# Half of a sum over heads moved from VectorE to TensorE, k and v laid out with the head last, and sixteen block ticks in the last scan group of a fused two-layer kernel

## The chip, the cores and the metric

The kernel runs on one core of one Trainium2 chip. The metric is the device time of one execution in microseconds; the comparison is between medians of several executions. Profiles are of one execution each, whose own time is given beside its span.

## The reference, cut to what matters

The input is 16 sequences of 256 tokens with 128 channels, 4,096 tokens in all. Two layers follow each other. Each adds an attention-like part and a mixture of experts (8 experts, 2 for each token, hidden size 512) to its normalised input. In layer 0 the attention-like part is a selective scan with 16 states per channel. In layer 1 it is an attention inside each token, over 16 heads of 8 channels:

```python
sK = softmax(swapaxes(K, -1, -2), axis=-1)      # over the heads
tran_V = einsum('bldh,blhe->blde', sK, V)       # per token: 8x8, summed over 16 heads
out = einsum('blhd,blde->blhe', softmax(Q, axis=-1), tran_V)
```

## The kernel before, in words

The tokens are 32 tiles of 128, in 8 groups of 4 tiles (TG). Every engine has its own program written out by hand; semaphores tie the programs together.

**Blocks and ticks.** The experts of a layer work on 72 blocks of 128 gathered rows. A tick is one step of the pipeline over the blocks, written into each engine's program at the same logical place. At tick T, GpSimd fetches the rows of block T+4 (L472) and sends the results of block T-6 (L478). TensorE transposes the blocks T and T+1 if T is even (block_turn, L800), runs the first expert layer for block T-2 (block_up, L812 to L820) and the second for block T-4 (block_down, L831 and L834). ScalarE copies the transposed rows (L606) and computes the Gelu (L614). The copy of a finished block T-5 out of PSUM into `res` is VectorE's in layer 0 (L1169) and ScalarE's in layer 1 (L621); block_down of the next block waits for it. Seven more ticks drain the pipeline.

**Layer 0.** A scan group has 16 steps n, one for each state. In a step TensorE spreads a row (L775) and adds a weighed product into `py` (y_sum, L789), three steps late. VectorE multiplies (L1180) and scans (L1188). GpSimd weighs the scan's result (L492), which is the last thing that it does in the step. The table TICKS gives the last group 11 ticks, 61 to 71, which `tick_at` spreads over its 16 steps; ticks 72 to 78 follow behind the last step. Then VectorE adds the scan's output to `x` (L1205, L1211), SyncE waits for every send and for that addition, and loads the results back (L394), which VectorE adds to `x` (combine, L1092).

**Layer 1.** A head group g takes 9 ticks on TensorE, whose tick counter i runs from 0 to 8. Behind tick i=1 stands head_products, the products for q, k and v of four tiles (L924) into the four banks of `pb`. ScalarE copies v out behind its tick 2 (L695) and runs two exponentials behind its tick 4 (L700), for which VectorE must have subtracted the maxima (L1309, L1312). VectorE has no ticks in this layer. It runs head_softmax(g), in which each of four tiles has a multiply k times v into `product` (L1327) and a sum over the 16 heads into `raw` (L1328), and then head_out(g), which first multiplies the sums by 1/sum(k) (L1335, this releases `pb` through the semaphore s_tran to the next head_products) and then forms and sums four more products (L1350, L1343). At its end all results of the blocks come back and combine runs again.

The names `q_`, `k_`, `v_`, `t_` are rows of the tile `work`, `raw` is the second half of `t_`, and `product` lies in the tile `decay`.

Of the kernel before, what the change touches and what calls it, by code (L numbers as in the profile page):

```python
# [21 lines left out]
P = 128  # L22
# [20 lines left out]
SUMLAG = 3  # L43
FETCHED = 3
BPG = 9
DRAIN = 7
BACK = 4
FR = 3
# [7 lines left out]
CHUNKS = PAIRS // CHUNK  # L56
POOL_HIGH = (1, 4, 6)
assert BLOCKS >= 2 * TILES + NE - 1 and all(sum(t) == BLOCKS for t in TICKS) and BLOCKS % XR == 0 and XR % 2 == 0 and BLOCKS % RR == 0


class Steps:
# [18 lines left out]
def build(nc, a, out):  # L80
    ctx = ExitStack()
    with ctx:
# [127 lines left out]
        s_xf, s_gb = sem("s_xf"), sem("s_gb")  # L210
        s_xg = sem("s_xg")
        s_qkv, s_v = sem("s_qkv"), sem("s_v")
        s_qks, s_qke = sem("s_qks"), sem("s_qke")
        s_tran = sem("s_tran")
        block = ctx.enter_context(nc.Block())
# [84 lines left out]

        def tick_at(g, n):

            first = LATE if g == 1 else 0
            here = ticks_of(0, g)
            for i, tick in enumerate(here):
                if n == first + (2 * i + 1) * (NS - first) // (2 * len(here)):
                    return tick
            return None
# [91 lines left out]
        def _(e):  # L400
# [45 lines left out]
            for l in range(2):  # L446
                if l == 1:
                    for g in range(0, GROUPS):
                        e.wait_ge(s_xn, g + (GROUPS + 1))
                        e.tensor_tensor(x_all[:, group(g)], x_all[:, group(g)], work_all[:, group(g)],  # L450
                                        ALU.add).then_inc(s_add, 1)
                    for g in range(0, GROUPS):
                        rows_low(1, g)

                e.wait_ge(s_slot, l + 1)
                for c in POOL_HIGH if l else range(CHUNKS):
                    if l or c >= 2:
                        e.wait_ge(s_inv, l * CHUNKS + c - 1)
                    highs(e, c).then_inc(s_high1, 1)

                def indices_in(l):

                    for k in range(2):
                        e.wait_ge(s_rout[k], 16 * (GROUPS // 2) * (l + 1))
                    e.wait_ge(s_idx, l + 1)

                def fetch(b):

                    at = l * BLOCKS + b
                    if at >= XR:  # L470
                        e.wait_ge(s_xr, (at - XR) // 2 + 1)
                    e.indirect_dma_start(xrow[:, b % XR, :], None, rows_dram[l],  # L472
                                         bass.IndirectOffsetOnAxis(row_of[:, b:b + 1], 0)).then_inc(s_row[b % XR], 16)

                def send(b):

                    e.wait_ge(s_res, l * BLOCKS + b + 1)
                    e.indirect_dma_start(res_dram[l], bass.IndirectOffsetOnAxis(pair_of[:, b:b + 1], 0),  # L478
                                         res[:, b % RR, :], None, bounds_check=NRES - 1,
                                         oob_is_err=False).then_inc(s_sent[b % RR], 16)  # L480

                def blocks_tick(tick):
                    if tick + AHEAD < BLOCKS:
                        fetch(tick + AHEAD)
                    if (b := block_at(tick, DOWN + 2)) is not None:
                        send(b)

                def weigh(at):

                    e.wait_ge(s_c[at % CR], 16 * (at // CR + 1))  # L490
                    e.wait_ge(s_scan, at + 1 + NS)
                    e.tensor_tensor(product_row(at), product_row(at), c_row(at), ALU.mult).then_inc(s_prod, 1)  # L492

                for at in range(NS, GROUPS * NS) if l == 0 else ():
                    if at == NS + FETCHED:
                        indices_in(0)
                        for b in range(AHEAD):
                            fetch(b)
                    if (tick := tick_at(at // NS, at % NS)) is not None:
                        blocks_tick(tick)  # L500
                    weigh(at)
                if l == 1:
                    indices_in(1)
                    for b in range(AHEAD):
                        fetch(b)
                for tick in range(BLOCKS + DRAIN) if l else range(BLOCKS, BLOCKS + DRAIN):
                    blocks_tick(tick)


# [1 line left out]
        def _(e):  # L511
# [119 lines left out]
            def scan_group(g, due):  # L631

                for n in range(NS):
                    if (tick := tick_at(g, n)) is not None:
                        blocks_tick(0, tick)
                    if n % WINDOW == 0 and 0 < g * NS + n <= (GROUPS - 1) * NS:
                        due.extend(range(g * NS + n - WINDOW, g * NS + n))
                    if due and (tick is None or tick % 2 == 0):
                        for at in due:
                            decay_of(at // NS + 1, at % NS)  # L640
                        due.clear()
                        if g > 0:
                            table_for(ACT.Gelu)
                if g == GROUPS - 1:
                    for tick in range(BLOCKS, BLOCKS + DRAIN):
                        blocks_tick(0, tick)

            e.wait_ge(s_wlo, 2 * NE)
# [43 lines left out]

            def v_out(g):
                e.wait_ge(s_qkv, g + 2)
                e.copy(work[:, 2, :].rearrange("p (t c) -> p t c", t=TG), pb[:, :, 2 * D:3 * D]).then_inc(s_v, 1)  # L695

            def head_exps(g):
                for k in range(2):
# [25 lines left out]
        def _(e):  # L724
# [139 lines left out]
            def scan_group(g, expert):  # L864
# [23 lines left out]
                if g == GROUPS - 1:  # L888
                    for n in range(NS - SUMLAG, NS):
                        y_sum(g, n)  # L890
                    for tick in range(BLOCKS, BLOCKS + DRAIN):
                        blocks_tick(0, tick, expert)
                    to_tokens(g)

# [25 lines left out]
            def head_products(g):  # L920
# [3 lines left out]
                    ins = e.matmul(pb[:, t, 0:3 * D], xTg[:, t * P:(t + 1) * P], wqkv[:, :], start=True, stop=True)  # L924
                ins.then_inc(s_qkv, 1)

            def head_group(g, expert):
                for i, tick in enumerate(ticks_of(1, g)):
                    blocks_tick(1, tick, expert)
                    if i == 1:  # L930
                        head_products(g)

            for c in range(CHUNKS):
                invert(1, c)
# [9 lines left out]
        def _(e):  # L944
# [268 lines left out]
            def scan_group(g):  # L1213
# [20 lines left out]
                    begin_scan(g + 1)  # L1234
                if g == GROUPS - 1:
                    skip_in(g)
                    for tick in range(BLOCKS, BLOCKS + DRAIN):
                        blocks_tick(0, tick)
                    end_scan(g)

# [60 lines left out]
            def head_softmax(g, i):  # L1301
# [3 lines left out]
                if i == 4:  # L1305
# [3 lines left out]
                    e.tensor_tensor(q_.rearrange("p (t h d) -> p t h d", t=TG, d=HD), psq,  # L1309
                                    qmax.rearrange("p (t h) -> p t h", t=TG).unsqueeze(3).to_broadcast(  # L1310
                                        [P, TG, HEADS, HD]), ALU.subtract).then_inc(s_qks, 1)
                    e.tensor_tensor(k_.rearrange("p (t h d) -> p t h d", t=TG, d=HD),  # L1312
                                    pb[:, :, D:2 * D].rearrange("p t (h d) -> p t h d", d=HD),
                                    kmax.rearrange("p (t d) -> p t d", t=TG).unsqueeze(2).to_broadcast(
                                        [P, TG, HEADS, HD]), ALU.subtract).then_inc(s_qks, 1)
                if i == 5:
                    e.wait_ge(s_qke, g * 2 + 2)
                    e.tensor_reduce(qsum, q_.rearrange("p (c d) -> p c d", d=HD), AX_X, ALU.add)
                    st.seq(e.tensor_reduce(ksum.rearrange("p (t d) -> p t d", t=TG),
                                           k_.rearrange("p (t h d) -> p t d h", t=TG, d=HD), AX_X, ALU.add))  # L1320
                    e.reciprocal(qsum, qsum)
                    st.seq(e.reciprocal(ksum, ksum))
                for t in {5: (0, 1), 6: (2, 3)}.get(i, ()):
                    heads_last = product[:, 0, t, :].rearrange("p (d c h) -> p d c h", d=HD, c=HD)
                    kt = k_[:, t * D:(t + 1) * D].rearrange("p (h d) -> p h d", d=HD).unsqueeze(3).to_broadcast(full)
                    vt = v_[:, t * D:(t + 1) * D].rearrange("p (h d) -> p h d", d=HD).unsqueeze(2).to_broadcast(full)
                    st.seq(e.tensor_tensor(heads_last.rearrange("p d c h -> p h d c"), kt, vt, ALU.mult))  # L1327
                    st.done(e.tensor_reduce(raw[:, t * HD * HD:(t + 1) * HD * HD].rearrange("p (d c) -> p d c", c=HD),  # L1328
                                            heads_last, AX_X, ALU.add))

            def head_out(g, i):

                if i == 0:
                    st.wait()
                    e.tensor_tensor(t_[:, 0:TG * HD * HD].rearrange("p (t c d) -> p t d c", t=TG, d=HD),  # L1335
                                    raw.rearrange("p (t d c) -> p t d c", t=TG, d=HD),
                                    ksum.rearrange("p (t d) -> p t d", t=TG).unsqueeze(3).to_broadcast(
                                        [P, TG, HD, HD]), ALU.mult).then_inc(s_tran, 1)
                    e.wait_ge(s_tran, g + 2)
                t = i - 1  # L1340
                if 0 <= t < TG:
# [66 lines left out]
```

## Time and profile before

| | |
|---|---|
| median of 3 runs | 905.4 us (904.91 to 907.34) |
| the profiled execution | 908.13 us, span 906.1 us |
| mean granted TensorE clock | 0.83 of full speed |
| busy, share of the span | VectorE 79%, TensorE matmul 71%, GpSimd 63%, ScalarE 46% |

The profiled execution lies 2.7 us over the median and 2.0 us over its own span. A busy share is an average over stages with different limits, so the two stages that the change touches are read one by one.

### The profile page before, as it was taken

The page shows a single profiled execution, that of the slowest core. Times are in us where ns is not written, and L with a number is a line of the kernel's source. Part 1 is how long each engine was busy: PE and PEld are TensorE (multiplying, and loading weights), DVE is VectorE, ACT ScalarE, POOL GpSimd, SP SyncE. Part 2 cuts the span into 40 slices and gives each one's busy share as a digit, 9 for nine tenths or more (in the row PEclk, how much of TensorE's full clock was granted, in tenths as well). Part 3 has the DMA queues.
Part 4 walks back from the last instruction along what each step waited for, and adds up shares of the span by engine and source line. Part 5 has one row for each costly group of instructions (what it writes and reads, how often), then busy time and mean ns, then how long its engine had stood idle before and what let it go on. Part 6 is the DMA issues. An engine that isn't in the chain of part 4 may idle for free.

```text
span 906.1 us, 15596 instructions
## 1 busy us (share of the span) xinstructions
PE 647.0 (71%) x4469; PEld 437.0 (48%) x4469; DVE 714.0 (79%) x1413; ACT 421.0 (46%) x692; POOL 571.9 (63%) x554
## 2 busy tenths in 40 slices
PE   0788037589999999999999105712889888988860
PEld 0333012246565666566566104712668666867650
DVE  4788899988776767766664387595599999999998
ACT  2566632347874847565722009300544545445520
POOL 1344168589888888888888105325677767866640
PEclk9855557889999999999999655555899999988985
DMA  6412322344444443433442420300111111111118
GB/s 184 153 53 71 118 81 83 91 127 134 122 115 116 122 121 119 116 115 122 119 122 72 135 66 1 93 1 6 42 37 40 42 34 40 43 39 38 37 42 250
DMA packets 68923, 78.40 MB, mean 87 GB/s; under 512 B 10608, under 2 KB 43862, under 8 KB 68848
## 3 DMA queue, kind: packets, MB, share of 16 engines
q1 hardware_dynamic: 55408, 57.46, 21.5%
q0 software_dynamic: 9216, 17.85, 7.1%
q10 hardware_dynamic: 4224, 2.10, 0.8%
q8 instruction: 46, 0.75, 0.3%
q14 instruction: 29, 0.24, 0.1%
HBM read 62.43 MB, written 15.99 MB: 87 GB/s over the span
## 4 chain that ended last, share of the span: by engine, by line
DVE 43%; POOL 20%; PE 16%; issue 11%; ACT 5%; DMA 2%; SPq 2%; POOLq 0%; DVEq 0%; ACTq 0%
POOL work L492 10%; DVE decay L1327 6%; POOL xrow L472 5%; DVE work L1343 4%; DVE work L1328 4%; DVE decay L1350 4%; DVE work L1188 4%; DVE x L1092 4%; POOL results L478 3%; PE po L834 3%; PE pb L789 3%; DVE arena L988 2%; POOL arena L284 2%; PE po L739 1%; ACT work L661 1%
## 5 line engine op out<-in xcount | busy, mean ns | idle before, releaser
L478 POOL DMA_INDIRECT results<-res,pair_of x144 | 166.8, 1159 | 78.4 <-ACT res L621 36.4
L472 POOL DMA_INDIRECT xrow<-rows,row_of x144 | 152.4, 1058 | 42.3 <-issue 26.8
L834 PE MATMUL po<-w2f,arena 128*128 x1152 | 172.9, 296 | 0.1
L1188 DVE TENSOR_TENSOR_SCAN work<-decay,pb 128x512 f32<-128x512 f32 x128 | 155.2, 1212 | 18.8 <-PE pb L789 17.6
L789 PE MATMUL pb<-work,idf 128*128 128x512 f32 x256 | 142.5, 646 | 12.3 <-POOL work L492 10.4
L834 PEld LDWEIGHTS po<-w2f,arena 128*128 128x128 f32 x1152 | 147.6, 200 | 3.3 <-issue 0.3
L614 ACT ACTIVATE arena<-ph 128x512 f32<-128x512 f32 x144 | 86.1, 598 | 127.2 <-PE ph L820 126.0
L818 PE MATMUL ph<-xrT,w1h 128*128 128x128 f16 x576 | 115.5, 225 | 0.1
L820 PE MATMUL ph<-xrT,w1l 128*128 128x128 f16 x576 | 114.6, 223 | 0.0
L819 PE MATMUL ph<-xrT,w1h 128*128 128x128 f16 x576 | 114.4, 223 | 0.0
L598 ACT ACTIVATE decay<-big,avec 128x510 f32<-128x510 f32 x128 | 83.0, 709 | 47.9 <-DVE work L1188 47.6
L1180 DVE TENSOR_TENSOR pb<-work,pb 128x512 f32<-128x512 f32 x128 | 86.5, 682 | 12.1 <-PE pb L775 11.7
L606 ACT COPY xrT<-px 128x512 f16<-128x512 f16 x72 | 42.2, 586 | 113.2 <-PE px L800 113.0
L284 POOL TENSOR_SCALAR arena<-count_h,mask 128x72 bf16<-128x72 bf16 x88 | 54.1, 617 | 57.2 <-DVE eid L1070 39.0
L492 POOL TENSOR_TENSOR work<-work 128x512 f32<-128x512 f32 x56 | 72.1, 1298 | 8.4 <-DVE work L1188 8.1
L775 PE MATMUL pb<-parts,pick 96*128 96x512 bf16 x128 | 51.8, 408 | 30.5 <-DVE work L1188 21.2
L492 POOL TENSOR_TENSOR work<-work,c_ring 128x512 f32<-128x512 f32 x56 | 71.7, 1299 | 1.6 <-DVE work L1188 1.4
L789 PEld LDWEIGHTS pb<-work,idf 128*128 128x128 f32 x256 | 46.7, 201 | 48.4 <-POOL work L492 36.9
L1169 DVE COPY res<-po 128x128 f32<-128x128 f32 x72 | 20.7, 288 | 62.4 <-PE po L834 62.3
L818 PEld LDWEIGHTS ph<-xrT,w1h 128*128 x576 | 57.1, 99 | 15.7 <-issue 3.6
L819 PEld LDWEIGHTS ph<-xrT,w1h 128*128 x576 | 57.8, 100 | 12.1 <-issue 1.8
L1327 DVE TENSOR_TENSOR decay<-work 128x1024 f32<-128x1024 f32 x32 | 60.6, 1893 | 0.3
(207 smaller groups left out, 1200.2 us busy)
## 6 DMA issues: line engine op xcount, KB each, us to landing
work<-c_rows SPq DMA_DIRECT2D x64, 256.0 KB, 3.2
c_ring<-c_rows SPq DMA_DIRECT2D x64, 256.0 KB, 3.3
decay<-in_w SPq DMA_DIRECT2D x16, 256.0 KB, 2.9
w2f<-in_w SPq DMA_DIRECT2D x8, 512.0 KB, 6.7
rows<-rows SPq DMA_DIRECT2D x16, 256.0 KB, 2.2
decay<-results SPq DMA_DIRECT2D x16, 256.0 KB, 4.1
big<-results SPq DMA_DIRECT2D x16, 256.0 KB, 4.7
xrow<-rows,row_of POOLq DMA_INDIRECT x144, 3.2
```

The source lines that it names most:

```text
L472: e.indirect_dma_start(xrow[:, b % XR, :], None, rows_dram[l], bass.IndirectOffsetOnAxis(row_of[:, b:b + 1], 0)).then_inc(s_row[b % XR], 16)
L478: e.indirect_dma_start(res_dram[l], bass.IndirectOffsetOnAxis(pair_of[:, b:b + 1], 0), res[:, b % RR, :], None, bounds_check=NRES - 1, oob ...
L492: e.tensor_tensor(product_row(at), product_row(at), c_row(at), ALU.mult).then_inc(s_prod, 1)
L614: e.activation(hid_f[:, b % FR, :], ph[:, b % 2, :], ACT.Gelu).then_inc(s_gelu, 1)
L789: e.matmul(py, idf[:, :], product_row(g * NS + n), start=(n == 0), stop=(n == NS - 1))\
L818: e.matmul(o, w1h[:, w], xh, start=False, stop=False)
L819: e.matmul(o, w1h[:, w], xl, start=False, stop=False)
L820: ins = e.matmul(o, w1l[:, w], xh, start=False, stop=(c == HC - 1))
L834: ins = e.matmul(o, hid_f[:, b % FR, c * P:(c + 1) * P], w2f[:, bass.ds(en * HID + (l * NE * HID + c * D), D)], start=False, stop=(c == HC ...
L1180: e.tensor_tensor(pb[:, at % 3, :], dx, pb[:, at % 3, :], ALU.mult).then_inc(s_bx, 1)
L1188: e.tensor_tensor_scan(product_row(at), decay[:, n, :], pb[:, at % 3, :], 0.0, ALU.mult, ALU.add).then_inc(s_scan, 1)
L1327: st.seq(e.tensor_tensor(heads_last.rearrange("p d c h -> p h d c"), kt, vt, ALU.mult))
```

## The change

Three things are changed.

1. In the last scan group of layer 0 each of the 16 steps has a tick: ticks 61 to 76 instead of 61 to 71. Behind the last step stand 2 ticks (77 and 78) instead of 7.
2. In layer 1, k and v lie in `work` with the head as last index. ScalarE's copy of v and VectorE's subtraction for k read PSUM with a step of 8 elements and write in order. The multiply k times v then reads and writes in order. Before, it wrote with a step of 16 elements (64 bytes). The sum of the exponentials of k reads in order.
3. The sum over heads of tiles 2 and 3 is taken from VectorE. Their products are formed first; TensorE adds them up in PSUM with 16 matmuls against the identity `idf` (head_sum), one for each head, behind tick i=7 of the group. Each moves 2 x 64 fp32 columns, which lie 16 elements (64 bytes) apart. VectorE's multiply by 1/sum(k) is split into two halves, and the second reads PSUM and waits for the semaphore s_tsum.

```diff
+SUMMED = 7
+CLOSE = sum(TICKS[0][:-1]) + NS
         def tick_at(g, n):
+            if g == GROUPS - 1:
+                return CLOSE - NS + n
@@ all four engines
-                    for tick in range(BLOCKS, BLOCKS + DRAIN):
+                    for tick in range(CLOSE, BLOCKS + DRAIN):
@@ v_out, ScalarE
-                e.copy(work[:, 2, :].rearrange("p (t c) -> p t c", t=TG), pb[:, :, 2 * D:3 * D]).then_inc(s_v, 1)
+                e.copy(work[:, 2, :].rearrange("p (t c h) -> p t c h", t=TG, c=HD),
+                       pb[:, :, 2 * D:3 * D].rearrange("p t (h c) -> p t c h", c=HD)).then_inc(s_v, 1)
@@ TensorE
+            def head_sum(g):
+                e.wait_ge(s_p1, g + 1)
+                heads = product[:, 0, 2:TG, :].rearrange("p t (c h) -> p t c h", h=HEADS)
+                for h in range(HEADS):
+                    ins = e.matmul(pb[:, 0, 0:2 * HD * HD].rearrange("p (t c) -> p t c", t=2), idf[:, :],
+                                   heads[:, :, :, h], start=(h == 0), stop=(h == HEADS - 1))
+                ins.then_inc(s_tsum, 1)
                     if i == 1:
                         head_products(g)
+                    if i == SUMMED:
+                        head_sum(g)
@@ head_softmax, VectorE
-                for t in {5: (0, 1), 6: (2, 3)}.get(i, ()):
+                for t in {5: (2, 3), 6: (0, 1)}.get(i, ()):
-                    st.seq(e.tensor_tensor(heads_last.rearrange("p d c h -> p h d c"), kt, vt, ALU.mult))
-                    st.done(e.tensor_reduce(raw[:, t * HD * HD:(t + 1) * HD * HD].rearrange("p (d c) -> p d c", c=HD),
-                                            heads_last, AX_X, ALU.add))
+                    ins = e.tensor_tensor(heads_last, kt, vt, ALU.mult)
+                    if t == TG - 1:
+                        ins.then_inc(s_p1, 1)
+                    if t < 2:
+                        st.seq(ins)
+                        st.done(e.tensor_reduce(raw[:, t * HD * HD:(t + 1) * HD * HD].rearrange("p (d c) -> p d c", c=HD),
+                                                heads_last, AX_X, ALU.add))
@@ head_out, VectorE
+                    half = TG * HD * HD // 2
+                    for at, sums in ((0, raw[:, 0:half]), (half, pb[:, 0, 0:half])):
+                        if at:
+                            e.wait_ge(s_tsum, g + 1)
+                        ins = e.tensor_tensor(t_[:, at:at + half].rearrange("p (t c d) -> p t d c", t=2, d=HD),
```

On TensorE, at the end of tick i=7 and the start of tick i=8 of a head group, the program now reads as below (`decay` is the tile in which `product` lies; L842 is the second expert layer, L834 before).

```order
L842 MATMUL po<-w2f,arena 128x128
L940 MATMUL pb<-decay,idf 128x128 [waits s_p1]
L940 MATMUL pb<-decay,idf 128x128 x15
L808 MATMUL px<-idh,xrow 128x128 [waits s_xrout,s_row5,s_row4]
```

The rows of L940 are new; before, the last L834 was followed at once by the next tick.

On VectorE, the sums and multiplies of one head group before, from the reciprocals to the first product of head_out:

```order
L1322 RECIPROCAL work<-work 128x32
L1327 TENSOR_TENSOR decay<-work 128x16x64
L1328 TENSOR_REDUCE work<-decay 128x64
L1327 TENSOR_TENSOR decay<-work 128x16x64
L1328 TENSOR_REDUCE work<-decay 128x64
L1327 TENSOR_TENSOR decay<-work 128x16x64
L1328 TENSOR_REDUCE work<-decay 128x64
L1327 TENSOR_TENSOR decay<-work 128x16x64
L1328 TENSOR_REDUCE work<-decay 128x64
L1335 TENSOR_TENSOR work<-work 128x4x8x8
L1350 TENSOR_TENSOR decay<-work 128x1024
```

and of the change:

```order
L1339 RECIPROCAL work<-work 128x32
L1345 TENSOR_TENSOR decay<-work 128x1024 x3
L1350 TENSOR_REDUCE work<-decay 128x64
L1345 TENSOR_TENSOR decay<-work 128x1024
L1350 TENSOR_REDUCE work<-decay 128x64
L1361 TENSOR_TENSOR work<-work 128x2x8x8
L1361 TENSOR_TENSOR work<-pb,work 128x2x8x8
L1377 TENSOR_TENSOR decay<-work 128x1024
```

Two of four reductions are gone, the multiplies of tiles 2 and 3 stand first, and the second half of the old L1335 reads `pb`.

On GpSimd, the end of layer 0's last scan group before (L478 sends a block's results, L492 weighs one step):

```order
L492 TENSOR_TENSOR work<-work 128x512
L478 DMA results<-res,pair_of 8192x128
L492 TENSOR_TENSOR work<-work 128x512
L492 TENSOR_TENSOR work<-work,c_ring 128x512
L478 DMA results<-res,pair_of 8192x128
L492 TENSOR_TENSOR work<-work,c_ring 128x512
L478 DMA results<-res,pair_of 8192x128 x6
```

and of the change (L485 sends, L499 weighs):

```order
L485 DMA results<-res,pair_of 8192x128
L499 TENSOR_TENSOR work<-work 128x512
L485 DMA results<-res,pair_of 8192x128
L499 TENSOR_TENSOR work<-work,c_ring 128x512
L485 DMA results<-res,pair_of 8192x128
L499 TENSOR_TENSOR work<-work,c_ring 128x512
L485 DMA results<-res,pair_of 8192x128
```

Five of the six sends that stood behind the last weighing now stand ahead of it.

## Rows read from the trace of the kernel before

**Rows 1.** The page's first line: span and instructions.

```profile
span 906.1 us, 15596 instructions
```

**Rows 2.** Chain that ended last, layer 1's end: start, length, what.

```profile
881.48 5.40 DMA big<-results
886.97 1.15 DVE x L1092 x4
```

**Rows 3.** Waits of TensorE, 645 to 853 us: total, times, longest.

```profile
PE po L831 <- ACT res L621: 22.9, 7, 3.9
```

**Rows 4.** VectorE's groups, 600 to 906 us: busy us, mean ns | idle.

```profile
L1327 DVE TENSOR_TENSOR decay<-work 128x1024 f32<-128x1024 f32 x32 | 60.6, 1893 | 0.3
L1350 DVE TENSOR_TENSOR decay<-work 128x1024 f32<-128x1024 f32 x32 | 39.6, 1238 | 0.3
L1328 DVE TENSOR_REDUCE work<-decay 128x64 f32<-128x1024 f32 x32 | 39.0, 1220 | 1.1
...
L1319 DVE TENSOR_REDUCE work<-work 128x32 f32<-128x512 f32 x8 | 8.5, 1065 | 0.0
...
L1309 DVE TENSOR_TENSOR work<-pb,work 128x512 f32<-128x512 f32 x8 | 5.5, 691 | 0.3
...
L1308 DVE TENSOR_REDUCE work<-pb 128x32 f32<-128x512 f32 x8 | 5.4, 681 | 0.0
...
L1335 DVE TENSOR_TENSOR work<-work 128x256 f32<-128x256 f32 x8 | 5.0, 624 | 0.3
```

**Rows 5.** TensorE's timeline, one head group: start us, length us, engine, line.

```profile
693.92 2.75 PE L924 MATMUL pb<-parts,work 128*128 128x384 f32 x8
696.51 0.39 PE L800 MATMUL px<-idh,xrow 128*128 128x128 f16 x4
...
697.62 0.22 PE L831 MATMUL po<-b_parts,chosen 128*128 128x128 f16 x1
698.62 0.38 PE L812 MATMUL ph<-chosen,b_parts 128*128 x1
...
700.51 0.39 PE L800 MATMUL px<-idh,xrow 128*128 128x128 f16 x4
...
703.63 0.39 PE L812 MATMUL ph<-chosen,b_parts 128*128 x1
...
708.19 0.29 PE L831 MATMUL po<-b_parts,chosen 128*128 128x128 f16 x1 [3.27 <-ACT res L621]
...
714.82 0.39 PE L800 MATMUL px<-idh,xrow 128*128 128x128 f16 x4
...
717.98 0.39 PE L812 MATMUL ph<-chosen,b_parts 128*128 x1 [0.18 <-issue]
...
720.32 0.39 PE L800 MATMUL px<-idh,xrow 128*128 128x128 f16 x4
```

**Rows 6.** TensorE's timeline, products of head groups 1 and 7.

```profile
663.51 2.85 PE L924 MATMUL pb<-parts,work 128*128 128x384 f32 x8
...
844.21 2.75 PE L924 MATMUL pb<-parts,work 128*128 128x384 f32 x8
```

**Rows 7.** GpSimd's timeline in layer 0's last scan group.

```profile
450.26 1.00 POOL L472 DMA_INDIRECT xrow<-rows,row_of  x1 [0.16 <-issue]
...
472.87 1.00 POOL L472 DMA_INDIRECT xrow<-rows,row_of  x1 [0.16 <-DVE work L1188]
474.18 1.02 POOL L478 DMA_INDIRECT results<-res,pair_of  x1 [0.30 <-issue]
...
476.66 1.01 POOL L472 DMA_INDIRECT xrow<-rows,row_of  x1 [0.16 <-issue]
...
491.34 1.28 POOL L492 TENSOR_TENSOR work<-work,c_ring 128x512 f32<-128x512 f32 x1
```

**Rows 8.** VectorE's timeline behind the last scan step.

```profile
493.85 0.75 DVE L1205 SCALAR_TENSOR_TENSOR work<-xT,cols,pb 128x512 f32<-128x512 f32 x1 [4.69 <-PE pb L789]
...
503.16 0.69 DVE L1211 TENSOR_TENSOR x<-x,pb 128x512 f32<-128x512 f32 x1
```

**Rows 9.** Chain that ended last, at layer 0's end.

```profile
503.79 2.37 DMA results<-res,pair_of
```

More of the change, by code:

```diff
@@ L212, in build @@
         s_qkv, s_v = sem("s_qkv"), sem("s_v")
+        s_p1, s_tsum = sem("s_p1"), sem("s_tsum")
         s_qks, s_qke = sem("s_qks"), sem("s_qke")
@@ L505, in _ @@
                         fetch(b)
-                for tick in range(BLOCKS + DRAIN) if l else range(BLOCKS, BLOCKS + DRAIN):
+                for tick in range(BLOCKS + DRAIN) if l else range(CLOSE, BLOCKS + DRAIN):
                     blocks_tick(tick)
@@ L890, in scan_group @@
                         y_sum(g, n)
-                    for tick in range(BLOCKS, BLOCKS + DRAIN):
+                    for tick in range(CLOSE, BLOCKS + DRAIN):
                         blocks_tick(0, tick, expert)
@@ L1236, in scan_group @@
                     skip_in(g)
-                    for tick in range(BLOCKS, BLOCKS + DRAIN):
+                    for tick in range(CLOSE, BLOCKS + DRAIN):
                         blocks_tick(0, tick)
@@ L1311, in head_softmax @@
                                         [P, TG, HEADS, HD]), ALU.subtract).then_inc(s_qks, 1)
[L1312 to L1315, printed above, removed]
+                    e.tensor_tensor(k_.rearrange("p (t d h) -> p t d h", t=TG, d=HD), psk,
+                                    kmax.rearrange("p (t d) -> p t d", t=TG).unsqueeze(3).to_broadcast(
+                                        [P, TG, HD, HEADS]), ALU.subtract).then_inc(s_qks, 1)
                 if i == 5:
@@ L1318, in head_softmax @@
                     e.tensor_reduce(qsum, q_.rearrange("p (c d) -> p c d", d=HD), AX_X, ALU.add)
-                    st.seq(e.tensor_reduce(ksum.rearrange("p (t d) -> p t d", t=TG),
-                                           k_.rearrange("p (t h d) -> p t d h", t=TG, d=HD), AX_X, ALU.add))
+                    st.seq(e.tensor_reduce(ksum, k_.rearrange("p (c h) -> p c h", h=HEADS), AX_X, ALU.add))
                     e.reciprocal(qsum, qsum)
                     st.seq(e.reciprocal(ksum, ksum))
-                for t in {5: (0, 1), 6: (2, 3)}.get(i, ()):
+                for t in {5: (2, 3), 6: (0, 1)}.get(i, ()):
                     heads_last = product[:, 0, t, :].rearrange("p (d c h) -> p d c h", d=HD, c=HD)
-                    kt = k_[:, t * D:(t + 1) * D].rearrange("p (h d) -> p h d", d=HD).unsqueeze(3).to_broadcast(full)
-                    vt = v_[:, t * D:(t + 1) * D].rearrange("p (h d) -> p h d", d=HD).unsqueeze(2).to_broadcast(full)
-                    st.seq(e.tensor_tensor(heads_last.rearrange("p d c h -> p h d c"), kt, vt, ALU.mult))
-                    st.done(e.tensor_reduce(raw[:, t * HD * HD:(t + 1) * HD * HD].rearrange("p (d c) -> p d c", c=HD),
-                                            heads_last, AX_X, ALU.add))
+                    last = [P, HD, HD, HEADS]
+                    kt = k_[:, t * D:(t + 1) * D].rearrange("p (d h) -> p d h", d=HD).unsqueeze(2).to_broadcast(last)
+                    vt = v_[:, t * D:(t + 1) * D].rearrange("p (c h) -> p c h", c=HD).unsqueeze(1).to_broadcast(last)
+                    ins = e.tensor_tensor(heads_last, kt, vt, ALU.mult)
[5 more added lines that the diff above has]
+                                                heads_last, AX_X, ALU.add))
             def head_out(g, i):
@@ L1334, in head_out @@
                     st.wait()
[L1335 to L1338, printed above, removed]
+                    half = TG * HD * HD // 2
[3 more added lines that the diff above has]
+                        ins = e.tensor_tensor(t_[:, at:at + half].rearrange("p (t c d) -> p t d c", t=2, d=HD),
+                                              sums.rearrange("p (t d c) -> p t d c", t=2, d=HD),
+                                              ksum[:, at // HD:(at + half) // HD].rearrange("p (t d) -> p t d", t=2)
+                                              .unsqueeze(3).to_broadcast([P, 2, HD, HD]), ALU.mult)
+                    ins.then_inc(s_tran, 1)
                     e.wait_ge(s_tran, g + 2)
```

## The prediction, on record before the changed kernel ran

> **What bounds the kernel now.** I read the page's span first, 906.1 us [rows 1], then the chain of waits, and then the two stages that the change touches.
>
> In layer 0's last scan group GpSimd is the bound. The reader is to see that its instructions follow each other with 0.16 to 0.30 us between them, and that these gaps are issue or a scan that came just late [rows 7]. Behind the last weighing, which ends at 491.34 + 1.28 = 492.6 us, six sends are left; the last one starts at 503.79 us and lands 2.37 us later, at 506.16 us [rows 9]. SyncE loads the results back from there. VectorE's last addition ends earlier, at 503.16 + 0.69 = 503.9 us [rows 8].
>
> In layer 1 VectorE is the bound, and TensorE follows it. In each head group TensorE stands still once, for 3 to 4 us, because ScalarE is held in its exponentials by VectorE and so copies no block out: seven such waits sum to 22.9 us [rows 3], and the one of group 2 took 3.27 us [rows 5]. TensorE's six periods from the products of group 1 to those of group 7 last (844.21 - 663.51) / 6 = 30.1 us each [rows 6]. At the end the block results come last: the load of `big` ends the wait of VectorE's combine at 886.97 us [rows 2]. So a delay of TensorE's last block moves the end by as much, and an earlier end of VectorE alone moves nothing.
>
> **VectorE in layer 1.** The multiply L1327 writes with a step of 64 bytes and takes 1893 ns for 1024 elements; L1350, of the same size, writes in order and takes 1238 ns [rows 4]. The changed multiply is of the second kind. Four save 4 x 0.655 = 2.6 us a group. Two reductions of 1.22 us go: 2.4 us. The reduction for the sum of k takes 1065 ns now, reading with a step of 32 bytes in SBUF; L1308, as large, with the same step but from PSUM, takes 681 ns [rows 4]. In order it should take as little: 0.4 us. L1335 at 624 ns becomes two halves of some 0.4 us (half of its elements each, with the fixed part of an instruction twice, an estimate): 0.2 us more. The subtraction for k reads PSUM with a step, which cost L1308 nothing; I price it at nothing, between 0 and 0.4 us. VectorE drops from some 30 to about 25 us a group. ScalarE's copy of v may grow by as much as its reduction on VectorE does from SBUF, 0.4 us; VectorE is then still busy with the group before, which hides it.
>
> **TensorE in layer 1 without its stall.** In group 2 a tick with a turn takes 703.63 - 700.51 = 3.12 us or 717.98 - 714.82 = 3.16, and one without 720.32 - 717.98 = 2.34 [rows 5]. The two ticks behind the products take only 700.51 - 696.51 = 4.00 us together instead of 5.48: while the array worked on the products, the queue filled up, and the next 1.48 us of issue were hidden. From the products to the first slow tick pass 700.51 - 693.92 = 6.59 us. With seven more ticks, of which four have a turn, a period without a stall is 6.59 + 4 x 3.14 + 3 x 2.34 = 26.2 us. Every other group has one turn less (-0.8), so the mean is 25.8 us. That is 4.3 us less than now: this is all the room that the new work has.
>
> **The price X of head_sum.** It is 16 fp32 matmuls of 128 columns, each run as two passes like those of L834, so 32 passes.
> - Lower bound, columns 4 bytes apart: from L831 at 697.62 to the next tick at 698.62 pass 1.00 us [rows 5], of which some 0.06 is L831 (an estimate from its share); eight passes in 0.94 us are 118 ns each. X = 32 x 0.118 = 3.8 us.
> - Upper bound, columns 64 bytes apart, each at the pace at which VectorE handles elements that far apart in SBUF. In order, 512 more elements cost 1238 - 691 = 547 ns, or 1.07 ns each. The step adds (1893 - 1238) / 1024 = 0.64 ns on a write, and (1065 - 681) / 512 = 0.75 ns on a read [rows 4]. That is 1.71 to 1.82 ns an element, so 219 to 233 ns a pass of 128. X = 7.0 to 7.5 us.
>
> No row shows TensorE reading with such a step. I take 7.0 us: a contiguous pass already takes 118 / 128 = 0.92 ns a column, so a column each 1.7 ns would be the slower of the two, and both kinds of access on VectorE, reads and writes, come to nearly the same time.
>
> A rule of the Trainium skill bears on this (SBUF — State Buffer, the box on cachelines in "Door 1: The DMA port swizzle"): the memory has lines of 16 bytes, an access that goes to a new line each time pays a penalty, and for fp32 the step that is still free ends at 4 elements. By VectorE's rows the trace agrees. The page gives no figure for TensorE; by its rule the sum comes out at the upper bound, without it at the lower.
>
> **The sum for layer 1.** Behind head_sum the queue is full again, so it gives 1.5 us back, as the products do. I allow 0.3 us a group for what stays of the wait for ScalarE (0 to 0.6, an estimate: both exponentials still follow VectorE's subtraction). The first group pays X - 1.5, since it had no such stall. The seven others pay 25.8 + X - 1.5 + 0.3 - 30.1 = X - 5.5 each. Together: 8X - 40. With X = 7.0 that is +16.0 us; with 3.8 it is -9.6.
>
> The wait for s_p1 costs nothing. From the end of one head_sum VectorE needs 0.8 us for its two halves, 4 x (1.24 + 1.22) + 1.4 = 11.2 us for the rest of head_out, 4 x 0.69 = 2.8 us up to the second subtraction, some 2.4 us until both exponentials and ScalarE's table are through, 2.3 us for sums and reciprocals and 2 x 1.24 = 2.5 us for two products, 22 us in all (from rows of its kind [rows 4]; the 2.4 and 2.3 are estimates). TensorE comes to the next head_sum after 31.6 - 7.0 = 24.6 us. The wait for s_tsum is where VectorE's 5 us go: it stands idle for TensorE, with the rest of head_out behind it, which releases the next products only three ticks later.
>
> **Layer 0's last group.** On GpSimd a step with fetch, send and weighing takes 476.66 - 472.87 = 3.79 us, and one without the fetch 476.66 - 474.18 = 2.48 us [rows 7]. The group starts at 450.26 us. Fetches end with tick 67, so there are 7 steps of the first kind and 9 of the second: 26.5 + 22.3 = 48.8, and the last weighing ends at 499.1 us instead of 492.6. The one send behind it starts at 499.3 and lands at 501.7. VectorE's addition follows too: L1205 ends 2.0 us behind the last weighing today (494.6 - 492.6) [rows 8]; with a transpose of 0.5 and the addition of 0.7 it ends at 502.3 us. So the load starts at 502.3 instead of 506.2: -3.9 us, all on the path. If TensorE, which has as much to do in these steps, holds GpSimd up, it is -2.5. I take -3.6.
>
> **Result.** 905.4 + 16.0 - 3.6 = 917.8 us. The profiled execution would be 908.1 + 12.4 = 920.5, since it lies 2.7 us over the median.
>
> **Rivals.**
> - *TensorE reads the columns at its usual pace* (X = 3.8 us). For it: its reads are its own, and rows of VectorE prove nothing about them. Against it: 1.7 ns an element on both sides of VectorE looks like the memory, not the engine. Time: 905.4 - 9.6 - 3.6 = 892.2 us; by its own terms 887 to 898. It decides below X = (40 + 3.6) / 8 = 5.45 us, or 170 ns a pass. Chance 0.30.
> - *A part of the penalty*, X near 5.5 us: 903 to 909 us. Nothing in the rows asks for it. Chance 0.08.
> - *A new wait beside the price*: VectorE's second half waits for TensorE, the products wait for VectorE, and ScalarE's two exponentials move behind TensorE's tick, so 1.5 us more a group, 12 us in all, on top of X = 7.0: 930 us. Against it: three ticks, over 7 us, lie between head_sum and the products, and VectorE needs 1 us to release them. Chance 0.04.
> - *The forecast*, X of 6.7 to 7.5 us: 912 to 923 us. Chance 0.58.
>
> **How the numbers follow.** A measurement of this kernel tells 0.3%, 2.7 us, from no change. Slower: 0.58 + 0.04 and a part of the middle case. Faster: 0.30 and a part of it. The range reaches from the middle of the first rival to the upper end of the forecast, 891 to 923.
>
> **What would show it.** TensorE's 32 passes of head_sum: 219 ns apart and the group 7.0 us long (right), or 118 ns (wrong, and then the kernel is faster). The products of groups 1 and 7 lie 6 x 31.6 us apart. The new multiply takes 1.24 us. VectorE waits 5 to 6 us a group in front of the half that reads `pb`, and TensorE's wait of 3 us at L831 is gone. In layer 0 the last weighing ends some 6.5 us later and the load starts some 4 us earlier.

## The result and the profile after

The changed kernel takes 922.1 us in the median of 8 runs (920.45 to 926.06), and the kernel before 906.0 us in the median of its 8 runs of the same series. The ratio is 1.018, with a 95% interval of 1.016 to 1.020: slower by 1.8%. Forecast were 917.8 us and a range of 891 to 923, so the time lies 4.3 us over the forecast and 0.9 us under the upper end of the range. The profiled execution took 920.73 us with a span of 919.0 us; the forecast for it was 920.5. That this fits better than the median is luck: the forecast took it to lie 2.7 us over the median, and it lies 1.4 us under it.

The page of the changed kernel says where the bound went. Its columns are as before.

```profile
span 919.0 us, 16100 instructions
...
PE 41%; DVE 19%; POOL 17%; issue 12%; ACT 6%; DMA 2%; SPq 2%; POOLq 0%; DVEq 0%; ACTq 0%
```

The chain that ended last now runs through TensorE for 41% of the span; before, that was VectorE's place, with 43%. The new matmuls are what it waits for. TensorE's timeline in head groups 0 to 2, and the products of group 7 (start us, length us, engine, line):

```profile
649.45 7.13 PE L940 MATMUL pb<-decay,idf 128*128 128x128 f32 x32
656.40 0.40 PE L808 MATMUL px<-idh,xrow 128*128 128x128 f16 x4
...
663.25 2.75 PE L932 MATMUL pb<-parts,work 128*128 128x384 f32 x8
...
704.35 0.39 PE L820 MATMUL ph<-chosen,b_parts 128*128 x1
706.44 0.23 PE L839 MATMUL po<-b_parts,chosen 128*128 128x128 f16 x1 [0.89 <-ACT res L628]
...
854.36 2.75 PE L932 MATMUL pb<-parts,work 128*128 128x384 f32 x8
```

From its start to the start of the next instruction head_sum fills 656.40 - 649.45 = 6.95 us, or 217 ns for each of 32 passes. (The length in its row, 7.13 us, holds the end of the last pass too, which overlaps with what follows; below, times of head_sum are taken from start to start.) The forecast was 219 ns a pass, and the measured one is nearly twice the 112 ns that a pass over neighbouring columns takes (e1 below). The products of groups 1 and 7 lie (854.36 - 663.25) / 6 = 31.85 us a group apart, against 30.1 [rows 6]. TensorE's long wait at the second expert layer [rows 3] has shrunk to 0.89 us here. The granted clock from 640 to 860 us was 1.00, against 0.91 to 0.94 in the stretches of the kernel before, so the price of head_sum is not a matter of the clock.

VectorE's groups from 600 to 920 us (busy us, mean ns, idle before them and who ended it), which answer to [rows 4]:

```profile
L1345 DVE TENSOR_TENSOR decay<-work 128x1024 f32<-128x1024 f32 x32 | 38.1, 1232 | 0.3
L1350 DVE TENSOR_REDUCE work<-decay 128x64 f32<-128x1024 f32 x16 | 19.5, 1220 | 0.5
...
L1336 DVE TENSOR_REDUCE work<-work 128x64 f32<-128x512 f32 x8 | 5.5, 686 | 27.1 <-ACT work L708 27.1
...
L1337 DVE TENSOR_REDUCE work<-work 128x32 f32<-128x512 f32 x8 | 5.4, 676 | 0.0
...
L1361 DVE TENSOR_TENSOR work<-work 128x128 f32<-128x128 f32 x8 | 3.2, 396 | 0.3
L1361 DVE TENSOR_TENSOR work<-pb,work 128x128 f32<-128x128 f32 x8 | 3.1, 388 | 35.2 <-PE pb L940 35.2
```

The multiply writes in order and fell from 1893 to 1232 ns, the reduction for the sum of k from 1065 to 676 ns, and 16 of 32 sums over heads are gone. All that VectorE saved it now waits: 35.2 us in front of the half that reads `pb`, and 27.1 us, against 6.4 us before, in front of the sums that need ScalarE's exponentials.

Who waited for whom in layer 1, from 645 to 870 us (total, times, longest):

```profile
DVE work L1361 <- PE pb L940: 30.7, 7, 4.5
DVE work L1336 <- ACT work L708: 25.6, 7, 3.7
...
PE po L839 <- ACT res L628: 5.2, 7, 0.9
```

The 22.9 us in seven waits of TensorE [rows 3] have become 5.2 us. The stall that was to make room for the new work is indeed used up; the work is simply longer than the room.

In layer 0, GpSimd's timeline in the last scan group answers to [rows 7]:

```profile
448.52 1.01 POOL L479 DMA_INDIRECT xrow<-rows,row_of  x1 [0.16 <-issue]
...
495.90 1.27 POOL L499 TENSOR_TENSOR work<-work,c_ring 128x512 f32<-128x512 f32 x1
497.34 1.00 POOL L485 DMA_INDIRECT results<-res,pair_of  x1 [0.17 <-issue]
```

and the chain behind the last weighing is:

```profile
497.23 2.02 PE pb L797 x2
...
499.27 0.76 DVE work L1224
...
500.07 1.13 PE pb L869 x4
...
501.22 0.70 DVE x L1230
...
503.33 0.43 SPq L401
```

From the group's start to the last weighing's end pass 497.17 - 448.52 = 48.65 us (forecast 48.8, before 42.4). One send is left behind it instead of six. The load starts at 503.33 us; in the profile before it started at 507.63. Of these 4.3 us only 2.6 were won behind the group's start: the group began 450.26 - 448.52 = 1.74 us earlier already.

### The profile page after: what moved, and what is told of

Read it like the earlier page. It is cut to its first block, busy times and chain, and to the rows that moved or that the text cites. A ratio compares the mean times of both kernels' runs of the same rounds, so it can differ in the third digit from the quotient of the medians.

```text
span 919.0 us, 16100 instructions
## 1 busy us (share of the span) xinstructions
PE 683.8 (74%) x4725; PEld 473.7 (52%) x4725; DVE 670.4 (73%) x1405; ACT 419.4 (46%) x692; POOL 572.3 (62%) x554
## 4 chain that ended last, share of the span: by engine, by line
PE 41%; DVE 19%; POOL 17%; issue 12%; ACT 6%; DMA 2%; SPq 2%; POOLq 0%; DVEq 0%; ACTq 0%
PE po L842 9%; POOL work L499 8%; PE pb L940 6%; POOL xrow L479 4%; PE pb L797 4%; DVE x L1111 4%; DVE work L1207 3%; POOL results L485 3%; PE ph L826 3%; PE ph L820 3%; PE pb L932 2%; PE ph L828 2%; PE ph L827 2%; PE po L747 2%; DVE arena L1007 2%
## 5 line engine op out<-in xcount | busy, mean ns | idle before, releaser
L485 POOL DMA_INDIRECT results<-res,pair_of x144 | 161.0, 1118 | 92.9 <-ACT res L628 56.5
L479 POOL DMA_INDIRECT xrow<-rows,row_of x144 | 158.5, 1100 | 41.4 <-issue 28.8
L842 PE MATMUL po<-w2f,arena 128*128 x1152 | 163.9, 285 | 0.0
L797 PE MATMUL pb<-work,idf 128*128 128x512 f32 x256 | 145.4, 657 | 13.3 <-POOL work L499 11.2
L621 ACT ACTIVATE arena<-ph 128x512 f32<-128x512 f32 x144 | 86.2, 598 | 138.8 <-PE ph L828 137.8
L842 PEld LDWEIGHTS po<-w2f,arena 128*128 128x128 f32 x1152 | 139.6, 191 | 2.7 <-issue 0.3
L826 PE MATMUL ph<-xrT,w1h 128*128 128x128 f16 x576 | 111.6, 221 | 0.1
L828 PE MATMUL ph<-xrT,w1l 128*128 128x128 f16 x576 | 110.9, 219 | 0.0
L827 PE MATMUL ph<-xrT,w1h 128*128 128x128 f16 x576 | 110.6, 219 | 0.0
L499 POOL TENSOR_TENSOR work<-work 128x512 f32<-128x512 f32 x56 | 72.2, 1299 | 8.4 <-DVE work L1207 8.1
L499 POOL TENSOR_TENSOR work<-work,c_ring 128x512 f32<-128x512 f32 x56 | 71.8, 1297 | 1.7 <-DVE work L1207 1.4
L1188 DVE COPY res<-po 128x128 f32<-128x128 f32 x72 | 20.8, 289 | 64.4 <-PE po L842 54.4
L826 PEld LDWEIGHTS ph<-xrT,w1h 128*128 x576 | 55.8, 97 | 16.5 <-issue 5.7
L827 PEld LDWEIGHTS ph<-xrT,w1h 128*128 x576 | 56.5, 98 | 11.3
L820 PE MATMUL ph<-chosen,b_parts 128*128 x144 | 55.0, 382 | 3.7 <-ACT arena L621 0.8
```

What stands on the lines that cost most here:

```text
L621: e.activation(hid_f[:, b % FR, :], ph[:, b % 2, :], ACT.Gelu).then_inc(s_gelu, 1)
L797: e.matmul(py, idf[:, :], product_row(g * NS + n), start=(n == 0), stop=(n == NS - 1))\
L826: e.matmul(o, w1h[:, w], xh, start=False, stop=False)
L827: e.matmul(o, w1h[:, w], xl, start=False, stop=False)
L828: ins = e.matmul(o, w1l[:, w], xh, start=False, stop=(c == HC - 1))
L842: ins = e.matmul(o, hid_f[:, b % FR, c * P:(c + 1) * P], w2f[:, bass.ds(en * HID + (l * NE * HID + c * D), D)], start=False, stop=(c == HC ...
```

## The experiments

Ten runs of eight kernels. Each is compared with runs of the kernel before on the same chip.

**The step of the columns (e1_adjacent).** Is it the 64 bytes between columns that cost 7 us, or the 32 passes? The matmuls stay what and where they are and read other columns.

```diff
-                heads = product[:, 0, 2:TG, :].rearrange("p t (c h) -> p t c h", h=HEADS)
+                heads = product[:, 0, 2:TG, :].rearrange("p t (h c) -> p t c h", h=HEADS)
```

> The changed kernel, but each of the 16 matmuls of head_sum moves 2 x 64 columns that lie next to each other (4 bytes apart) instead of 64 bytes apart; so what it adds up are not the heads. Count, size and place of the matmuls stay. Theory (the step of the columns sets the price): a pass falls from 218 to about 118 ns, head_sum from 7.0 to 3.8 us, and since TensorE bounds every head group the time falls by 8 x 3.2 = 25 us, to 897 us, under the kernel before. Rival (32 passes into one PSUM bank cost 7 us however they are read): 922 us, no change.

Measured: 896.9 us (896.0 to 899.3), ratio to the kernel before 0.989 (0.987 to 0.992). TensorE's timeline, one group:

```profile
708.06 3.74 PE L940 MATMUL pb<-decay,idf 128*128 128x128 f32 x32
711.63 0.39 PE L808 MATMUL px<-idh,xrow 128*128 128x128 f16 x4
```

The step alone makes 25 us, and it alone decides the sign. As many matmuls into the same bank cost 711.63 - 708.06 = 3.57 us, 112 ns a pass, when their columns are neighbours; the rival has fallen. This kernel is also what the prediction's first rival described, TensorE reading at its usual pace: that was put at 892 us, and this came to 897.

**From which step on (e2_steps).** The step differs by head group: 1, 2, 3, 4, 6, 8, 16 and 1 elements.

```diff
+                step = (1, 2, 3, 4, 6, 8, 16, 1)[g]
+                heads = product[:, 0, 2:TG, 0:HD * HD * step].rearrange("p t (c s) -> p t c s", s=step)
...
-                                   heads[:, :, :, h], start=(h == 0), stop=(h == HEADS - 1))
+                                   heads[:, :, :, h % step], start=(h == 0), stop=(h == HEADS - 1))
```

> The changed kernel, but the columns of head_sum lie 1, 2, 3, 4, 6, 8, 16 and 1 elements apart in head groups 0 to 7 (what is added up are not the heads, except in group 6). It is for the pass times alone. Theory (a 16-byte line that is read only once costs double): 118 ns a pass at steps 1 and 2, something between at 3, and about 218 ns from step 4 on, the same at 4, 6, 8 and 16. Rival 1 (any step other than 1 costs the full price): 218 ns already at step 2. Rival 2 (the price grows with the distance): 16 clearly dearer than 4.

TensorE's timeline, groups 0 to 6 (start, length):

```profile
651.50 3.74 PE L941 MATMUL pb<-decay,idf 128*128 128x128 f32 x32
680.28 3.79 PE L941 MATMUL pb<-decay,idf 128*128 128x128 f32 x32
708.76 5.67 PE L941 MATMUL pb<-decay,idf 128*128 128x128 f32 x32
739.36 7.42 PE L941 MATMUL pb<-decay,idf 128*128 128x128 f32 x32
771.56 7.51 PE L941 MATMUL pb<-decay,idf 128*128 128x128 f32 x32
803.64 7.62 PE L941 MATMUL pb<-decay,idf 128*128 128x128 f32 x32
836.03 7.13 PE L941 MATMUL pb<-decay,idf 128*128 128x128 f32 x32
```

Each length is some 0.15 to 0.2 us over the time up to the next instruction. Taken up to there, steps 1 and 2 cost 112 and 114 ns a pass, step 3 costs 172, steps 4, 6 and 8 cost 226, 229 and 233, and step 16 costs 217. So a step of 8 bytes is all but free, 12 bytes cost somewhat over half of the penalty, and from 16 bytes on the full price is due, within 7% the same whatever the distance. Both rivals have fallen. (The kernel as a whole, a mixture of these groups, took 912.8 us in its one run.)

The middle value fits lines of 16 bytes, of which one that is read only once costs double. At a step of 12 bytes, four columns span 48 bytes and so touch three lines: one line is read twice in a row and two are read once. Two of four columns at the double price make a factor of 1.5, and 172 / 112 is 1.54.

This is the rule on 16-byte lines of the Trainium skill (SBUF — State Buffer, "Door 1: The DMA port swizzle"), which asks for two accesses to a line; here the trace agrees on TensorE too, and puts the price at a factor of 1.9 to 2.1 for fp32. The same box says that one can stride up to 4 fp32 elements for free. There the trace does not agree: a step of 3 already costs half of the penalty, and one of 4 all of it.

**Four heads at once (e6_four_heads).** The same sum with the lines used fully: 4 matmuls move 512 columns in runs of four neighbours, and VectorE adds the four part sums and then multiplies by 1/sum(k) in one piece again. TensorE's part of the edit:

```diff
-                for h in range(HEADS):
-                    ins = e.matmul(pb[:, 0, 0:2 * HD * HD].rearrange("p (t c) -> p t c", t=2), idf[:, :],
-                                   heads[:, :, :, h], start=(h == 0), stop=(h == HEADS - 1))
+                for h in range(0, HEADS, 4):
+                    ins = e.matmul(pb[:, 0, 0:8 * HD * HD].rearrange("p (t c r) -> p t c r", t=2, r=4), idf[:, :],
+                                   heads[:, :, :, h:h + 4], start=(h == 0), stop=(h == HEADS - 4))
```

> The changed kernel, right in its sums, but each matmul of head_sum takes four heads at once: 4 matmuls that move 512 columns, in runs of four that lie next to each other (16 bytes) with the next run 64 bytes on. PSUM then holds four part sums, which VectorE reduces (512 to 128 elements from PSUM, 0.7 us). As many columns pass through TensorE as before. Theory (the price is for a 16-byte line that is read only once; a run of four reads each line four times): 8 passes of some 430 ns, head_sum 3.5 us, 922 - 8 x 3.5 = 894 us. Rival (any jump of 64 bytes costs, or the price is per column moved out of order): 7 us or somewhat less, 915 to 922 us.

Measured: 894.3 us (893.7 to 895.5), ratio 0.986 (0.982 to 0.989).

```profile
707.43 3.60 PE L940 MATMUL pb<-decay,idf 128*128 128x512 f32 x8
```

Eight passes over 512 columns take 3.60 us, or 429 ns each from start to start, 0.84 ns a column. As many columns pass through the array as in the changed kernel, but each line that is touched is read four times. One column in four still begins a new run 64 bytes on, and that costs nothing that can be seen: a column costs no more than among the neighbours of e1 (0.87 ns). The penalty is gone, and the rival has fallen.

**The layout without head_sum (e3_layout_only).** VectorE takes all four sums; layout and ticks stay.

```diff
-                    if i == SUMMED:
-                        head_sum(g)
-                for t in {5: (2, 3), 6: (0, 1)}.get(i, ()):
+                for t in {5: (0, 1), 6: (2, 3)}.get(i, ()):
```

> The changed kernel without head_sum: k and v with the head last and the 16 ticks stay, VectorE takes all four sums itself. Theory (the layout is the gain, the sum on TensorE the loss): VectorE needs 29.9 - 4 x 0.66 - 0.4 = 26.9 us a group, TensorE 25.8; so 8 x 3.0 = 24 us less than before and 4 us for the ticks: 878 us. Rival (the wait for ScalarE's exponentials keeps TensorE at 28 us or more whatever VectorE does): 887 us or more. Rival (the layout gives nothing where it counts): 902 us.

The split of VectorE's multiply by 1/sum(k) is undone with it. Measured: 883.0 us (880.7 to 885.3), ratio 0.972 (0.970 to 0.975). Again beside e10 below: 882.4 us, 0.975 (0.973 to 0.977). TensorE's products of groups 1 and 7, in the first of the two profiles:

```profile
661.35 2.75 PE L932 MATMUL pb<-parts,work 128*128 128x384 f32 x8
...
822.95 2.75 PE L932 MATMUL pb<-parts,work 128*128 128x384 f32 x8
```

The period is (822.95 - 661.35) / 6 = 26.93 us, as computed from VectorE's rows, so the first rival (28 us or more) has fallen, and by its time so has the second (902 us). The expected 878 us counted eight such periods. The first group does not have one: the time from its products to those of group 1 is TensorE's in every kernel (27.5 us before, 27.9 here). So the layout is worth some 20 us, and head_sum on top of it costs 39 to 40.

**The ticks alone (e4_ticks_only), and the heads alone (e8_heads_only).**

```diff
+CLOSE = sum(TICKS[0][:-1]) + NS
+            if g == GROUPS - 1:
+                return CLOSE - NS + n
-                    for tick in range(BLOCKS, BLOCKS + DRAIN):
+                    for tick in range(CLOSE, BLOCKS + DRAIN):
```

> The kernel before with nothing but the 16 ticks in the last scan group. Theory: the load of the results starts 4 us earlier, and all behind it moves up: 906.0 - 4 = 902 us. Rival (TensorE's fuller steps hold GpSimd up, or the end of layer 0 is hidden anyway): 905 to 906 us.

> The changed kernel without the 16 ticks: layout and head_sum only, the last scan group as before. Theory (the two parts add up, and the ticks alone gave 3.4 us): 922 + 3.4 = 925.5 us. Rival (the parts hide each other): 922 us.

Measured: ticks alone 903.4 us (900.95 to 906.03), ratio 0.9962 (0.9946 to 0.9978); heads alone 927.1 us (924.2 to 928.0), ratio 1.021 (1.017 to 1.025). The ticks give 3.4 us, and the heads cost 19 to 20 us. Their sum, some 16 us, is the change's 16.1: the parts add up.

**One tile (e5_one_tile), and one tile with four heads at once (e7_one_tile_four_heads, again as e10_one_tile_again).** The first reads tile 3 alone as the changed kernel does, the second as e6 does.

```diff
-                heads = product[:, 0, 2:TG, :].rearrange("p t (c h) -> p t c h", h=HEADS)
+                heads = product[:, 0, 3:TG, :].rearrange("p t (c h) -> p t c h", h=HEADS)
```

> The changed kernel with the sum of tile 3 alone on TensorE (16 matmuls of 64 columns, 64 bytes apart), the other three on VectorE. Theory (columns at 1.7 ns each): 32 passes of 110 ns, head_sum 3.5 us, TensorE still the bound with 28.4 us a group against VectorE's 26: 922 - 8 x 3.5 = 894 us. Rival (loading the weights for each pass sets a floor of some 124 ns): 3.9 us and 897 us. Either way slower than VectorE taking all four sums (883 us).

> Both of the two before: tile 3 alone, four heads at once, 4 matmuls of 256 columns in runs of four. Theory: 8 passes of 220 ns, head_sum 1.8 us; TensorE 26.4 us a group, VectorE 26.2 (a reduction of 256 elements from PSUM, 0.4 us, for one of 1.22): some 0.4 us a group under VectorE taking all four sums, so 880 us. Rival (the waits between the two engines eat what is left): 883 us or more.

Measured: e5 898.0 us (896.0 to 901.7), 0.990 (0.987 to 0.993); e7 880.5 us (879.1 to 882.7), 0.971 (0.967 to 0.975).

```profile
708.65 3.72 PE L940 MATMUL pb<-decay,idf 128*128 128x64 f32 x32
712.19 0.40 PE L808 MATMUL px<-idh,xrow 128*128 128x128 f16 x4
```

In e5 half as many columns take 712.19 - 708.65 = 3.54 us, 111 ns a pass of 64 columns. That is the theory's 3.5 us, and the rival's floor of 124 ns is not there. A floor near 111 ns, the time of a pass over 128 neighbours, can't be told from the columns' own price here, 64 at 1.7 ns. The time of the whole kernel came to the rival's 897 us nevertheless, for another reason: its period is 28.75 us, not 28.4, as e1's is 28.73 with nearly the same head_sum. TensorE's remaining wait for ScalarE, below, is what both have beside it.

```profile
730.09 1.89 PE L940 MATMUL pb<-decay,idf 128*128 128x256 f32 x8
```

In e7 head_sum takes 1.73 us from start to start. The two best kernels lie so near each other that they were run again, side by side, with more runs.

> The layout and the ticks, all four sums on VectorE, once more beside the next kernel on one chip, to tell the two apart. Expected 882 to 883 us; if TensorE's share is worth anything, over the next kernel by 0.3 us a group, 2.4 us.

> The layout and the ticks, tile 3 on TensorE in 4 matmuls of four heads each, once more on the same chip. Expected 880 us, 0.3% under the kernel before this one. Rival: no difference that can be told.

Measured: 882.4 us (882.1 to 884.8) and 879.9 us (878.4 to 880.6), so 2.4 us between the medians, and the two sets of runs do not overlap. The ratios to the kernel before are 0.975 (0.973 to 0.977) and 0.971 (0.970 to 0.973). The periods in their profiles are 26.91 and 26.71 us. A small, well-read share of the sum on TensorE does pay, by about 0.3%. This is the fastest version, 26 us under the kernel before and 42 under the changed one.

## Why the prediction was right, step by step

**Price of head_sum: right.** 6.95 us measured for 7.0. The price was taken from VectorE's reads and writes at such steps, and carried over to TensorE with no row of its own. e1, e2 and e6 show that this was the right ground: it is the line, not the count, the bank or the distance. The paces of the two engines are even the same at the same step. At 32 bytes VectorE's reads came to 1.82 ns an element and TensorE's 233 ns a pass make 1.82 ns a column; at 64 bytes VectorE's writes came to 1.71 ns, and TensorE's 217 ns make 1.70. These are two pairs, one of them a write against a read. The lower bound was a little high, 118 ns a pass where e1 measured 112.

**TensorE's period without its stall: nearly right.** Forecast 31.6 us with head_sum, measured 31.85. With e1's 3.57 us the same sum gives 28.2; measured, from its products at 661.58 and 833.96 us, 28.7. Missing are 0.3 us in the one and 0.5 to 0.6 us in the other. The allowance for the wait for ScalarE was 0.3 us, and TensorE still waits 5.2 / 7 = 0.74 us a group there, in e1 6.2 / 8 = 0.78. That is 0.4 to 0.5 us more and makes up most of what is missing, if every part of this wait is on the path, which was not tried apart. The wait for s_p1 cost nothing, as forecast: from the end of head_sum in group 1 (688.30 us) VectorE had its two products ready at 710.56, after 22.3 us (forecast 22), and TensorE came for them at 713.01.

In the group above, TensorE's wait ended when ScalarE had finished its exponentials:

```profile
703.60 1.28 ACT L708 ACT_TABLE_LOAD   x1
704.90 1.15 ACT L708 ACTIVATE work<-work 128x512 f32<-128x512 f32 x2
705.95 0.25 ACT L628 COPY res<-po 128x128 f32<-128x128 f32 x1
```

VectorE had its last subtraction (L1331) ready at 702.6 us, so the order of the wait has turned round: VectorE no longer holds ScalarE, which comes to its exponentials only behind the Gelu (L621) of TensorE's tick.

**VectorE's share: right in size, half right in place.** Multiply 1.23 us for 1.24, sum of k 0.68 for 0.68, halves 0.40 and 0.39. Forecast was that VectorE waits 5 to 6 us a group in front of the half that reads `pb`. It waits 35.2 / 8 = 4.4 there and 27.1 / 8 = 3.4 in front of L1336, for ScalarE.

**The sum for layer 1: 2 us short.** The term that was too small is, as far as the rows show, the allowance for the wait for ScalarE. Forecast +16.0. The profiles give, from the first products on: first group 32.65 against 27.53 us (+5.1, forecast +5.5), six periods +10.4 (forecast +9.0), and from the last products to the end 64.64 against 61.89 us (+2.8, forecast +1.5). That is +18.3 us. Seven groups with 0.44 us more of that wait than was allowed make 3 us, and the first group cost 0.4 us less than forecast.

**The ticks: right.** Forecast -3.6, measured -3.4 by themselves (-2.0 to -4.9). The weighing ended when it should, but in the profile of the changed kernel the way behind it was longer than before: 2.02 us for the last two passes of the sum instead of 1.13, and 1.13 us for the four transposes instead of 0.60. The windows of this profile show TensorE's clock fall there (us, then busy us and count of each engine, granted clock, DMA):

```profile
492.00:497.00 5.00, 2.89 (x7) 0.75 (x5) 1.42 (x2) 0.00 (x0) 4.63 (x5) 1.00 0.02 2
497.00:501.00 4.00, 2.93 (x6) 1.14 (x6) 0.75 (x1) 0.00 (x0) 1.17 (x2) 0.54 0.01 0
```

With its blocks done ahead of the last weighings, TensorE stood idle in between (1.00 and 1.33 us before its last two sums), and in the second stretch the granted clock was 0.54, near its lower level of 1.2 GHz. In the profile of the ticks alone TensorE waited 1.14 and 1.33 us at the same place, the clock stayed at 1.00, and the passes took 1.13 us and the transposes 0.66. So the idle time alone does not decide it, and what does stays open. From the last group's first fetch to the load pass 57.4 and 57.5 us in the two profiles without the ticks. With them it is 53.4 us in seven of ten profiles, a gain of 4.0 us. In the other three (the changed kernel's, e5's and e6's), where the passes took 1.6 to 2.0 us, it is 54.4 to 54.8.

**The rivals.** The usual pace, 0.30: not so here, but real once the columns are neighbours (e1). Part of the penalty, 0.08: that is what a step of 3 elements costs. A new wait beside the price, 0.04: ScalarE's exponentials did move behind TensorE's tick, as this rival had it, but at 0.4 us a group over the allowance and not 1.5.

## What to carry to other kernels

When work is moved to another engine, price its reads on that engine by how many bytes apart they are, not by its busy time or its count of elements; a matmul over columns 16 or more bytes apart in fp32 takes twice as long. If a sum over a last index has to go through TensorE, move several of the neighbouring elements at once and add the few part sums elsewhere. And when one change makes the bound engine faster and also takes work from it, try the first alone: here the layout by itself gained 20 us, and the work taken over was more than the other engine had room for.

## What the runs showed of the hardware

- TensorE's moving reads slow down with the step as VectorE's accesses do. In fp32, per pass of 128 columns and from start to start, a column takes 0.87 to 0.89 ns at steps of 1 and 2 elements, 1.34 at 3, 1.77 to 1.82 at 4 to 8 and 1.70 at 16 (e1, e2). In runs of four neighbours 64 bytes apart it takes 0.84 ns (e6).
- Steps of 4 to 8 elements came out 4 to 7% dearer than one of 16. Not explained.
- A pass of 64 columns at 64 bytes apart takes 111 ns, as long as one of 128 neighbours (112 ns).
- Reading PSUM with a step of 8 elements costs nothing on VectorE (680 ns for 512 elements at L1331, as at L1312 before) and nothing on ScalarE (580 ns for the copy of v, 581 before).
